# The encoder biases of a recommendation tower: high and low words in one product per bank

## The chip, the cores and the metric

The kernel runs as one program on all 8 cores of a Trainium2 chip, each core on 128 of the 1024 samples with the whole set of weights read from HBM. Its time is that of the slowest core, in device microseconds. The profile is of one execution, on the core that took longest.

## The reference

Two encoders of the same form ("r" and "i", real and imaginary) turn the dense input x (2048 columns) into four vectors of 512. Attention, an interference stage and a small top network follow. The change touches only the biases `b1` and `b2` here:

```python
def enc(W1, b1, g, be, W2, b2):
    h = jax.nn.gelu(_ln(x @ W1.T + b1, g, be), approximate=False)
    return (h @ W2.T + b2).reshape(Bsz, N, D)
sr = enc(er_W1, er_b1, er_g1, er_be1, er_W2, er_b2)
si = enc(ei_W1, ei_b1, ei_g1, ei_be1, ei_W2, ei_b2)
...
qr = heads(sr @ Wq_r.T + bq_r)
```

The four layers are 2048 by 2048 each, so each bias has 2048 values.

## The kernel before

**Weights.** The weights arrive as units of 128 rows by 2048 float32 words (1 MiB), in a fixed order: 16 units for each of W1 of r (`w1r`), W1 of i (`w1i`), W2 of r (`w2r`) and W2 of i (`w2i`), then 8 units of the attention's projections (`w_split`: the first is that of the values, V_R; the third, V_I), then x once more and 17 plain ones (`w_plain`). They go into six buffers `raw`. The queue of SP (SyncE) issues them one after another in program order, and from the seventh on it waits first for the buffer to be free, which is when DVE has made the low words of the unit that was in it (`released`).

**Two words.** TensorE multiplies in float32r, which holds fewer bits than float32. So each half unit is split: ACT copies it to float32r (`w_hi`, L379), DVE subtracts that from the original (`w_lo`, L659), and PE makes three products, high by high, high by low and low by high (`layer_unit`, L968). An output of 2048 columns fills four PSUM banks, and a layer uses either the low four or the high four.

**Biases.** `enc_bias` is 4 rows (one for each layer) by 2048. One DMA on SP's queue brings it between unit 4 and unit 5. In chunks of 512, ACT makes `bias_hi` (L390) and DVE `bias_lo` (L670) while units 8 to 11 pass. `sel` holds for each layer a 4 by 128 matrix that is 1 in the layer's row and 0 in the others; ACT makes it from `ident`. When the 16 units of a layer are done, `layer_bias` (L977) adds the bias to each of the four banks by two products: `sel` by the chunk of `bias_hi`, then `sel` by the chunk of `bias_lo`. Each has a contraction of 4 rows. After each bank it signals `g_done`.

**What follows the last bias.** In program order PE does: `layer_bias(1, 1)`; the first value projection, `values(0, 0)` (L1004); four groups of transposes, `turn_s(1, n)` (L954), that turn the fourth layer's output; then the other value projections and the query and key projections (L1017). The transposes read `z`, into which ACT copies the four banks (`s_copy(1, n)`, L438), and in ACT's program these copies stand behind the splitting of V_I. ACT then takes the result of `values(0, 0)` out of PSUM into `v_sb` (L443), converts the turned output into `hs` (L431), and takes out the next value results.

**Start.** POOL (GpSimd) writes `ident` (a memset and a select), writes `eps`, and issues three small DMAs (`vecs`, `cols`, `ids`) and four gathers. DVE makes `mask` (128 by 32) from `ident`: the value in row p and column b is 1 where p modulo 32 is b.

Of the kernel before, what the change touches and what calls it, by code (L numbers as in the profile page):

```python
# [19 lines left out]
ALU = mybir.AluOpType  # L20
ACT = mybir.ActivationFunctionType
AX = mybir.AxisListType
F32 = mybir.dt.float32
F32R = mybir.dt.float32r
# [4 lines left out]
P = 128  # L29
# [11 lines left out]
UNIT = HID  # L41
# [38 lines left out]
BIAS_AFTER = G1_R + 8  # L80
# [7 lines left out]

BQ_R, BQ_I, BK_R, BK_I, BV_R, BV_I, BO_R, BO_I, POST_G, POST_BE, B_TOP1 = range(11)
FILLS = 2 * N + 4 * DT  # L90

TURNS = (0, 2, 1, 3, 4, 5, 6, 7)
O_I_BANK = (0, 3, 1, 2)
# [21 lines left out]
def build_program(nc):  # L115
# [9 lines left out]
    enc_bias = dram("enc_bias", [4, UNIT])  # L125
# [18 lines left out]
    with ExitStack() as ctx:  # L144
        def sb(name, shape, dt=F32, scope=ctx):
            return scope.enter_context(nc.sbuf_tensor(name, shape, dt))
# [27 lines left out]
        with ExitStack() as early:  # L174
            w_hi = sb("w_hi", [P, WORDS, HALF], F32R, early)
            w_lo = sb("w_lo", [P, WORDS, HALF], F32R, early)


            with ExitStack() as same:
                o_t = sb("o_t", [P, 2, 2, DT, D], F32R, same)  # L180
            hs = sb("hs", [P, 4, UNIT], F32R, early)
            with ExitStack() as same:
                x_hi = sb("x_hi", [P, KT, P], F32R, same)
                x_lo = sb("x_lo", [P, KT, P], F32R, same)
            v_sb = sb("v_sb", [P, N, 2, D], F32, early)
            with ExitStack() as same:
                z = sb("z", [P, UNIT], F32, same)
                hb = sb("h_before_split", [P, UNIT], F32, same)
            att_tmp = sb("att_tmp", [P, N, N, P], F32, early)
            o_first = sb("o_first", [P, 4, N, P], F32, early)  # L190
            with ExitStack() as same:
                bias_raw = sb("bias_raw", [4, UNIT], F32, same)
                bias_hi = sb("bias_hi", [4, UNIT], F32R, same)
                bias_lo = sb("bias_lo", [4, UNIT], F32R, same)
            q_st = sb("q_st", [P, 2, 2, D], F32, early)
            k_st = sb("k_st", [P, 2, 2, 2, D], F32, early)
            with ExitStack() as same:
                sel = sb("sel", [4, 4, P], F32R, same)
            o_last = sb("o_last", [P, 4, N, P], F32, early)


# [33 lines left out]
        def bank(i):  # L235
            return (low_banks if i < 4 else high_banks)[:, (i % 4) * D:(i % 4 + 1) * D]
# [5 lines left out]
        names = """cols_loaded vecs_loaded ids_loaded bias_loaded rows_loaded gathered out_stored  # L242
            ident_step ident_made consts sel_ready neg_made
            x_hi_ready x_lo_ready w_hi_ready w_lo_ready w_used
            bias_hi_ready bias_lo_ready g_done var_ready std_ready norm_made z_ready z_turned gelu_made
            h_hi_ready h_lo_ready top_x_done x1_copied
            s_copied s_turned s_hi_ready s_lo_ready
            proj_done proj_free score_done score_free scored root_ready exp_in exp_ready att_done
# [61 lines left out]
        @block.sync  # L310
        def _(sp):
            def load_x(q):
                sp.dma_start(z[:, q * 512:(q + 1) * 512].rearrange("p (k b) -> p k b", k=4),
                             x_in[:, 4 * q:4 * q + 4, :]).then_inc(x_loaded[q], 16)

            load_x(0)
            for u in range(UNITS):
                if u >= RAW:
                    for signal, value in released(u - RAW):
                        sp.wait_ge(signal, value)  # L320
                start, end = HALF if u == 0 else 0, DT * TOP2 if u == TOP2W else UNIT
                if u == 0:
                    sp.dma_start(unit_raw(u)[:, 0:HALF], unit_source(u)[:, 0:HALF]).then_inc(first_half_loaded, 16)
                sp.dma_start(unit_raw(u)[:, start:end], unit_source(u)[:, start:end]).then_inc(raw_loaded[u % RAW], 16)
                if 1 <= u <= 3:
                    load_x(u)
                if u == 4:
                    sp.dma_start(bias_raw[:, :], enc_bias).then_inc(S["bias_loaded"], 16)
            sp.wait_ge(S["y_ready_out"], 1)
            sp.dma_start(out, y_out[:, :]).then_inc(S["out_stored"], 16)  # L330
            sp.wait_ge(S["out_stored"], 16)

        @block.gpsimd
        def _(pool):
            def mark_zeros(s):

                half, n = divmod(s, N)
                at = cols_of(half)
                first, k = pair_at(n)
                pool.wait_ge(S["n2_ready"], s + 1)  # L340
                pool.tensor_scalar(zero[:, n, at], cos[:, n, at], TINY, None, ALU.is_equal).then_inc(S["zero_made"], 1)
                if n:
                    pool.wait_ge(S["zero_made"], s + 1)
                    pool.tensor_tensor(pair_zero[:, first:first + k, at], zero[:, 0:n, at],
                                       zero[:, n:n + 1, at].broadcast_to([P, n, DH]), ALU.add).then_inc(S["pz_ready"], 1)

            pool.memset(ident[:, :], 0.0).then_inc(S["ident_step"], 1)
            pool.wait_ge(S["ident_step"], 1)
            pool.affine_select(out=ident[:, :], in_=ident[:, :], compare_op=ALU.not_equal, fill=1.0, base=0,
                               pattern=[[-1, P]], channel_multiplier=1).then_inc(S["ident_made"], 1)  # L350
            pool.memset(eps[:, :], EPS_LN).then_inc(S["consts"], 1)
            pool.dma_start(vecs[:, :, :], vecs_in).then_inc(S["vecs_loaded"], 16)
            pool.dma_start(cols[:, :, :], cols_in).then_inc(S["cols_loaded"], 16)
            pool.dma_start(ids[:, :], ids_in).then_inc(S["ids_loaded"], 16)
            pool.wait_ge(S["ids_loaded"], 16)
            for f in range(N):
                pool.indirect_dma_start(strength[:, f, :], None, tables[f],
                                        bass.IndirectOffsetOnAxis(ap=ids[:, f:f + 1], axis=0))\
                    .then_inc(S["gathered"], 16)

            pool.wait_ge(S["o_turned"], 8)
            pool.dma_start(rows[:, :], rows_in).then_inc(S["rows_loaded"], 16)
            for s in range(2 * N):
                mark_zeros(s)

        @block.scalar
        def _(act):
# [13 lines left out]
                act.copy(x_hi[:, 4 * q:4 * q + 4, :], z[:, q * 512:(q + 1) * 512].rearrange("p (k b) -> p k b", k=4))\  # L383
                   .then_inc(S["x_hi_ready"], 1)

            def bias_words(k):

                at = slice(k * 512, (k + 1) * 512)
                act.wait_ge(S["bias_loaded"], 16)
                act.copy(bias_hi[:, at], bias_raw[:, at]).then_inc(S["bias_hi_ready"], 1)  # L390
                if k < 3:
                    return
                act.wait_ge(S["ident_made"], 1)
                act.copy(sel[:, :, :], ident[0:4, 0:4].unsqueeze(2).broadcast_to([4, 4, P])).then_inc(S["sel_ready"], 1)

            def std(e):
                if e == 0:
# [140 lines left out]
            for u in range(V_I + 1):  # L538
                if u in (0, 1, 2, 3):
                    x_words(u)  # L540
                split_hi(u)
                if BIAS_AFTER <= u < BIAS_AFTER + 4:
                    bias_words(u - BIAS_AFTER)
                for e in range(2):
                    if u == STD_AFTER[e]:
                        std(e)
                    if Z_AFTER[e] <= u < Z_AFTER[e] + 4:
                        normalize(e, u - Z_AFTER[e])
                    if u in range(GELU_AFTER[e], GELU_AFTER[e] + 4 * GELU_EVERY, GELU_EVERY):
                        gelu_chunk(e, (u - GELU_AFTER[e]) // GELU_EVERY)  # L550
                if S_EVAC_AFTER <= u < S_EVAC_AFTER + N:
                    s_copy(0, u - S_EVAC_AFTER)
                if S_SPLIT_AFTER <= u < S_SPLIT_AFTER + N:
                    s_words(0, u - S_SPLIT_AFTER)
# [82 lines left out]
        def _(dve):  # L637
# [14 lines left out]
            c = Steps()  # L652
# [13 lines left out]

            def bias_rest(k):
                at = slice(k * 512, (k + 1) * 512)
                dve.wait_ge(S["bias_hi_ready"], k + 1)
                dve.tensor_tensor(bias_lo[:, at], bias_raw[:, at], bias_hi[:, at], ALU.subtract)\  # L670
                   .then_inc(S["bias_lo_ready"], 1)

            def stats(e, ks):
                for k in ks:
# [276 lines left out]
        def _(pe):  # L951
# [20 lines left out]
            def layer_bias(layer, e):  # L972
                pe.wait_ge(S["sel_ready"], 1)
                pe.wait_ge(S["bias_lo_ready"], 4)
                for c in range(4):
                    for rows_of in (bias_hi, bias_lo):
                        mm = pe.matmul(bank(4 * e + c), sel[:, 2 * layer + e, :], rows_of[:, c * 512:(c + 1) * 512],  # L977
                                       start=False, stop=rows_of is bias_lo)
                    mm.then_inc(S["g_done"], 1)

            def turn_z(e, k):
                if (e, k) == (0, 0):
# [369 lines left out]
```

## Time and profile before

| | |
|---|---|
| Time before, median of 3 runs | 467.38 us (464.74, 467.38, 467.90) |
| Time of the profiled execution | 470.45 us |
| Its span on the slowest core, core 2 | 468.6 us |
| Spans of the eight cores | 462.0 to 468.6 us |
| Granted TensorE clock, mean of each core | 0.964 to 0.989 of full speed |
| PE busy | 426.7 us, 91% |
| DVE busy | 317.4 us, 68% |
| ACT busy | 277.7 us, 59% |
| POOL busy | 23.2 us, 5% |
| Moved by DMA | 95.85 MB, mean 205 GB/s |

The profiled execution's time has 1.85 us outside its span. Busy shares are means over the whole span. The stages have different limits, so the views below are read stage by stage; the share of PE in particular counts matmuls that overlap in the pipeline.

### The profile page before, as it was taken

To read this page: it belongs to the slowest core of one execution; us is meant where nothing else is said; L and a number is where in the kernel's file an instruction comes from. 1 tells how busy PE (TensorE), PEld (TensorE's weight loads), DVE (VectorE), ACT (ScalarE), POOL (GpSimd) and SP (SyncE) were. 2 spreads that over 40 slices of the span, in tenths; PEclk is the share of its full clock that TensorE was granted. 3 is DMA by queue.
4 is the path that set the end of the run, shared out by engine and by line. 5 is a ranking of instruction groups with operands and counts; after the bars stand their busy time and mean duration, and the time that the engine had idled before them with its cause. 6 is when DMAs were issued, how large, how long until landed. Compare 5 with 4: busy or idle time off the path is not lost.

```text
span 468.6 us, 5111 instructions; the slowest of 8 cores (462.0 to 468.6 us)
## 1 busy us (share of the span) xinstructions
PE 426.7 (91%) x1938; PEld 340.8 (73%) x1938; DVE 317.4 (68%) x475; ACT 277.7 (59%) x399; POOL 23.2 (5%) x29
## 2 busy tenths in 40 slices
PE   2488989989999999999999999997979999999991
PEld 1365767867788777887688878774768888889971
DVE  2376977968995897886733697799882259548410
ACT  3365866899889997776758686751544322140430
POOL 2300000000000000000000000000000124131000
PEclk9999998999999998999999999998999999999996
DMA  7999999999999999999945022200095344210000
GB/s 189 272 335 301 348 333 343 327 342 328 329 343 339 338 323 341 339 337 336 339 162 182 0 90 91 90 1 1 10 287 196 115 156 179 92 45 1 1 0 0
DMA packets 14224, 95.85 MB, mean 205 GB/s; under 512 B 1876, under 2 KB 1892, under 8 KB 2932
## 3 DMA queue, kind: packets, MB, share of 16 engines
q1 hardware_dynamic: 13832, 94.94, 60.7%
q0 software_dynamic: 368, 0.59, 0.5%
q8 instruction: 15, 0.25, 0.2%
q14 instruction: 9, 0.07, 0.1%
HBM read 95.52 MB, written 0.00 MB: 204 GB/s over the span
## 4 chain that ended last, share of the span: by engine, by line
PE 40%; DMA 30%; DVE 17%; ACT 8%; issue 3%; SPq 0%; DVEq 0%; ACTq 0%
DMA raw<-w1r 11%; DMA raw<-w1i 7%; PE low_banks L1017 6%; DMA raw<-w2i 6%; DVE w_lo L659 6%; PE high_banks L1102 6%; PE high_banks L1108 6%; PE low_banks L1004 4%; DMA raw<-w_split 3%; DMA raw<-w2r 3%; PE high_banks L968 3%; PE low_banks L968 3%; ACT w_hi L379 3%; DVE att_tmp L767 2%; DVE w_att L753 2%
## 5 line engine op out<-in xcount | busy, mean ns | idle before, releaser
L659 DVE TENSOR_TENSOR w_lo<-raw,w_hi 128x1024 fp32r<-128x1024 f32 x144 | 169.6, 1220 | 60.5 <-ACT w_hi L379 60.2
L379 ACT CAST w_hi<-raw 128x1024 fp32r<-128x1024 f32 x144 | 143.3, 1047 | 45.5 <-DMA raw<-w1r 16.8
L968 PE MATMUL low_banks<-w_hi,x_hi 128*128 128x512 f32 x64 | 28.2, 441 | 20.4 <-DVE w_lo L659 20.2
L968 PE MATMUL high_banks<-w_hi,hs 128*128 128x512 f32 x128 | 42.2, 405 | 0.4 <-DVE w_lo L659 0.4
L968 PE MATMUL low_banks<-w_hi,hs 128*128 128x512 f32 x128 | 41.9, 400 | 0.5 <-DVE w_lo L659 0.5
L1017 PE MATMUL low_banks<-hs,w_hi 128*128 128x512 f32 x128 | 39.8, 392 | 0.0
L968 PEld LDWEIGHTS low_banks<-w_hi,x_hi 128*128 128x128 f32 x64 | 12.9, 201 | 29.0 <-DVE w_lo L659 15.0
L968 PEld LDWEIGHTS low_banks<-w_hi,hs 128*128 128x128 f32 x128 | 24.0, 188 | 7.9 <-DVE w_lo L659 2.4
L1102 PE MATMUL high_banks<-raw,a_re 128*128 128x256 f32 x128 | 29.0, 380 | 0.4 <-ACT a_re L494 0.4
L968 PEld LDWEIGHTS high_banks<-w_hi,hs 128*128 128x128 f32 x128 | 24.7, 193 | 6.4 <-DVE w_lo L659 0.8
L968 PE MATMUL high_banks<-w_hi,x_hi 128*128 128x512 f32 x64 | 26.8, 418 | 1.6 <-DVE w_lo L659 1.6
L1017 PEld LDWEIGHTS low_banks<-hs,w_hi 128*128 128x128 f32 x128 | 24.0, 188 | 4.9
L1102 PEld LDWEIGHTS high_banks<-raw,a_re 128*128 128x128 f32 x128 | 24.2, 190 | 3.9 <-issue 0.6
L968 PE MATMUL low_banks<-w_hi,x_lo 128*128 128x512 f32 x64 | 26.5, 414 | 0.0
L968 PE MATMUL low_banks<-w_lo,x_hi 128*128 128x512 f32 x64 | 26.5, 414 | 0.0
L508 ACT COPY ri<-high_banks 128x512 f32<-128x512 f32 x8 | 4.7, 586 | 35.9 <-PE high_banks L1108 35.9
L968 PE MATMUL high_banks<-w_hi,x_lo 128*128 128x512 f32 x64 | 25.8, 402 | 0.0
L968 PE MATMUL high_banks<-w_lo,hs 128*128 128x512 f32 x64 | 25.6, 400 | 0.0
L968 PE MATMUL high_banks<-w_lo,x_hi 128*128 128x512 f32 x64 | 25.6, 400 | 0.0
L968 PE MATMUL low_banks<-w_lo,hs 128*128 128x512 f32 x64 | 25.0, 391 | 0.0
L1017 PE MATMUL low_banks<-hs,w_lo 128*128 128x512 f32 x64 | 24.9, 389 | 0.0
L456 ACT ACTIVATE k_st<-low_banks,cols_sb 64x512 f32<-64x512 f32 x24 | 16.4, 685 | 8.2 <-PE low_banks L1017 8.0
(180 smaller groups left out, 740.4 us busy)
## 6 DMA issues: line engine op xcount, KB each, us to landing
raw<-w1i SPq DMA_DIRECT2D x16, 1024.0 KB, 15.4
raw<-w2r SPq DMA_DIRECT2D x16, 1024.0 KB, 13.6
raw<-w2i SPq DMA_DIRECT2D x16, 1024.0 KB, 15.2
raw<-w_plain SPq DMA_DIRECT2D x16, 1024.0 KB, 6.0
raw<-w1r SPq DMA_DIRECT2D x15, 1024.0 KB, 16.9
raw<-w_split SPq DMA_DIRECT2D x8, 1024.0 KB, 15.7
z<-x SPq DMA_DIRECT2D x4, 256.0 KB, 16.8
raw<-w1r SPq DMA_DIRECT2D x2, 512.0 KB, 7.0
```

What stands on the lines that cost most here:

```text
L379: act.copy(words(h)[0], unit_raw(u)[:, half * HALF:(half + 1) * HALF]).then_inc(S["w_hi_ready"], 1)
L456: return act.activation(dst[rows_out, :].rearrange("p (g n b) -> p g n b", g=GROUPS, n=N), src[rows_in, :].rearrange("p (n g b) -> p g n b ...
L508: act.copy(ri[:, :, n, cols_of(half)], bank(4 + s % 2).rearrange("p (j c) -> p j c", j=2))\
L659: dve.tensor_tensor(lo, unit_raw(u)[:, half * HALF:(half + 1) * HALF], hi, ALU.subtract)\
L753: a = c.step(dve.tensor_tensor(w_att[dst, n, :, 2 * ft:2 * ft + 2].rearrange("p m h -> p h m"), mag_g[src, g], inv_g[src, g].unsqueeze(2). ...
L767: b = c.step(dve.tensor_tensor(att_tmp[:, n].rearrange("p m (h d) -> p m h d", h=2), v, w, ALU.mult))
L968: mm = pe.matmul(bank(4 * e + c), x[a_][:, k, :], w[b_][:, chunk * 512:(chunk + 1) * 512], start=k + j == 0, stop=False)
L1004: mm = pe.matmul(fill_bank(f), s_of(part, a_)[:, kt, n * P:(n + 1) * P], w[b_][:, i * 512:(i + 1) * 512], start=kt + j == 0, stop=kt == 3 ...
L1017: mm = pe.matmul(fill_bank(f), w[a_][:, which, kt, :], s_of(part, b_)[:, kt, :], start=kt + j == 0, stop=kt == 3 and j == 2)
L1102: pe.matmul(int_place(s, part), a_re[:, kt, at], w[:, kt, :], start=part + kt == 0, stop=False)
L1108: mm = pe.matmul(int_place(s, part), a_[:, kt, at], w[:, kt, :], start=False, stop=part + kt == DT)
```

## The change

The two sets of words come to lie in one tile, `bias_words`, of 36 rows: the high words in rows 0 to 3, the low words in rows 32 to 35, and zeros in between. `sel` has 36 rows too and is made from `mask`, whose rows 0 to 3 and 32 to 35 both hold the identity in the first four columns. One product with a contraction of 36 rows then adds both parts, so that `layer_bias` issues 4 products in place of 8. For this, `bias_raw` also has 36 rows: POOL clears it at the start, SP waits for that (`bias_zeroed`), and then issues two DMAs of the same 4 rows, one into rows 0 to 3 and one into rows 32 to 35. ACT converts all 36 rows; DVE subtracts in rows 32 to 35 only.

```diff
-                bias_raw = sb("bias_raw", [4, UNIT], F32, same)
-                bias_hi = sb("bias_hi", [4, UNIT], F32R, same)
-                bias_lo = sb("bias_lo", [4, UNIT], F32R, same)
+                bias_raw = sb("bias_raw", [BIAS_ROWS, UNIT], F32, same)
+                bias_words = sb("bias_words", [BIAS_ROWS, UNIT], F32R, same)
...
-                sel = sb("sel", [4, 4, P], F32R, same)
+                sel = sb("sel", [BIAS_ROWS, 4, P], F32R, same)
...
                 if u == 4:
-                    sp.dma_start(bias_raw[:, :], enc_bias).then_inc(S["bias_loaded"], 16)
+                    sp.wait_ge(S["bias_zeroed"], 1)
+                    sp.dma_start(bias_raw[0:4, :], enc_bias).then_inc(S["bias_loaded"], 16)
+                    sp.dma_start(bias_raw[LOW_ROW:BIAS_ROWS, :], enc_bias).then_inc(S["bias_loaded"], 16)
...
+            pool.memset(bias_raw[:, :], 0.0).then_inc(S["bias_zeroed"], 1)
             pool.dma_start(vecs[:, :, :], vecs_in).then_inc(S["vecs_loaded"], 16)
...
-                act.wait_ge(S["bias_loaded"], 16)
-                act.copy(bias_hi[:, at], bias_raw[:, at]).then_inc(S["bias_hi_ready"], 1)
+                act.wait_ge(S["bias_loaded"], 32)
+                act.copy(bias_words[:, at], bias_raw[:, at]).then_inc(S["bias_hi_ready"], 1)
                 if k < 3:
                     return
-                act.wait_ge(S["ident_made"], 1)
-                act.copy(sel[:, :, :], ident[0:4, 0:4].unsqueeze(2).broadcast_to([4, 4, P])).then_inc(S["sel_ready"], 1)
+                act.copy(sel[:, :, :], mask[0:BIAS_ROWS, 0:4].unsqueeze(2).broadcast_to([BIAS_ROWS, 4, P]))\
+                   .then_inc(S["sel_ready"], 1)
...
+                low = bias_words[LOW_ROW:BIAS_ROWS, at]
                 dve.wait_ge(S["bias_hi_ready"], k + 1)
-                dve.tensor_tensor(bias_lo[:, at], bias_raw[:, at], bias_hi[:, at], ALU.subtract)\
-                   .then_inc(S["bias_lo_ready"], 1)
+                dve.tensor_tensor(low, bias_raw[LOW_ROW:BIAS_ROWS, at], low, ALU.subtract).then_inc(S["bias_lo_ready"], 1)
...
-                    for rows_of in (bias_hi, bias_lo):
-                        mm = pe.matmul(bank(4 * e + c), sel[:, 2 * layer + e, :], rows_of[:, c * 512:(c + 1) * 512],
-                                       start=False, stop=rows_of is bias_lo)
-                    mm.then_inc(S["g_done"], 1)
+                    pe.matmul(bank(4 * e + c), sel[:, 2 * layer + e, :], bias_words[:, c * 512:(c + 1) * 512],
+                              start=False, stop=True).then_inc(S["g_done"], 1)
```

On PE, at the end of the fourth encoder layer (`layer_bias(1, 1)`, the last of four such places), the program before reads:

```order
L968 MATMUL high_banks<-w_hi,hs 128x512
L977 MATMUL high_banks<-bias_hi,sel 128x512
L977 MATMUL high_banks<-bias_lo,sel 128x512
L977 MATMUL high_banks<-bias_hi,sel 128x512
L977 MATMUL high_banks<-bias_lo,sel 128x512
L977 MATMUL high_banks<-bias_hi,sel 128x512
L977 MATMUL high_banks<-bias_lo,sel 128x512
L977 MATMUL high_banks<-bias_hi,sel 128x512
L977 MATMUL high_banks<-bias_lo,sel 128x512
L1004 MATMUL low_banks<-w_hi,hs 128x512
```

The same place on PE after the change:

```order
L971 MATMUL high_banks<-w_lo,hs 128x512
L971 MATMUL high_banks<-w_hi,hs 128x512 x2
L971 MATMUL high_banks<-w_lo,hs 128x512
L971 MATMUL high_banks<-w_hi,hs 128x512
L979 MATMUL high_banks<-bias_words,sel 128x512 x4
L1005 MATMUL low_banks<-w_hi,hs 128x512
```

Four products have gone, and the value projection stands directly behind the four that are left.

On SP's queue at the start, where the biases stand between unit 4 (the row of `w1r` ahead of them) and unit 5, the program before reads:

```order
L324 DMA raw<-w1r 128x2048
L313 DMA z<-x 128x512
L324 DMA raw<-w1r 128x2048
L328 DMA bias_raw<-enc_bias 4x2048
L324 DMA raw<-w1r 128x2048
```

After the change, SP's queue and the wait in it:

```order
L324 DMA raw<-w1r 128x2048
L313 DMA z<-x 128x512
L324 DMA raw<-w1r 128x2048
L329 DMA bias_raw<-enc_bias 4x2048 [waits s_bias_zeroed]
L330 DMA bias_raw<-enc_bias 4x2048
L324 DMA raw<-w1r 128x2048
```

Unit 5 and every later load now stand behind one more DMA and behind a wait for POOL, whose program has one memset of 36 by 2048 more, ahead of its first DMA.

## Rows read from the trace of the kernel before

**Rows 1.** The page: DMA busy tenths in 40 slices, and GB/s.

```profile
DMA  7999999999999999999945022200095344210000
GB/s 189 272 335 301 348 333 343 327 342 328 329 343 339 338 323 341 339 337 336 339 162 182 0 90 91 90 1 1 10 287 196 115 156 179 92 45 1 1 0 0
```

**Rows 2.** Stretches of core 2: us, busy of each engine, clock, DMA, GB/s.

```profile
10.00:20.00 10.00, 4.83 (x11) 2.81 (x9) 2.00 (x3) 2.72 (x4) 3.89 (x4) 1.00 0.97 228
...
220.00:230.00 10.00, 8.88 (x36) 6.11 (x34) 8.25 (x8) 7.19 (x8) 0.00 (x0) 1.00 0.99 333
...
240.00:250.00 10.00, 10.00 (x46) 8.29 (x45) 3.53 (x4) 8.53 (x12) 0.00 (x0) 1.00 0.36 137
```

**Rows 3.** The stretch from 10 us on core 0, same columns.

```profile
10.00:20.00 10.00, 7.40 (x19) 5.40 (x18) 5.77 (x6) 4.95 (x7) 4.18 (x4) 0.88 0.99 362
```

**Rows 4.** Waits of ACT, 60 to 230 us: us in total, times, longest.

```profile
ACT w_hi L379 <- DMA raw<-w2i: 14.3, 14, 1.8
ACT w_hi L379 <- DMA raw<-w1i: 6.7, 7, 2.0
```

**Rows 5.** The chain that ended last: start us, us, what.

```profile
211.83 15.89 DMA raw<-w_split
...
230.28 2.12 PE high_banks L954 x16
232.40 8.20 PE low_banks L1004 x36
```

**Rows 6.** Timeline of PE, core 2, the fourth bias and after.

```profile
224.24 0.49 PE L977 MATMUL high_banks<-bias_hi,sel 4*128 4x512 f32 x1
...
225.97 0.38 PE L977 MATMUL high_banks<-bias_lo,sel 4*128 4x512 f32 x1
...
228.91 0.39 PE L1004 MATMUL low_banks<-w_hi,hs 128*128 128x512 f32 x1
230.28 2.12 PE L954 MATMUL high_banks<-ident,z 128*128 128x128 f32 x16 [0.98 <-ACT z L438]
```

**Rows 7.** Timeline of ACT, core 2, same place.

```profile
227.75 2.00 ACT L379 CAST w_hi<-raw 128x1024 fp32r<-128x1024 f32 x2 [0.48 <-DMA raw<-w_split]
229.65 2.04 ACT L438 COPY z<-high_banks 128x512 f32<-128x512 f32 x4
...
231.66 0.60 ACT L443 COPY v_sb<-low_banks 128x512 f32<-128x512 f32 x1
...
235.20 0.59 ACT L443 COPY v_sb<-low_banks 128x512 f32<-128x512 f32 x1 [0.98 <-PE low_banks L1004]
```

**Rows 8.** Timeline of all engines at the start, core 2.

```profile
0.73 0.20 POOL L347 MEMSET ident<- 128x128 f32 x1 [0.29 <-POOLq L1348]
...
1.43 0.09 POOL L351 MEMSET eps<- 128x1 f32 x1
...
4.60 0.62 ACT L383 CAST x_hi<-z 128x512 fp32r<-128x512 f32 x1 [2.58 <-DMA z<-x]
...
7.90 0.73 SPq L328 DMA_DIRECT2D bias_raw<-enc_bias  x1
8.67 0.35 SPq L324 DMA_DIRECT2D raw<-w1r  x1
```

**Rows 9.** The tile bias_raw: duration ns min/median/max, first and last start us.

```profile
L390 ACT CAST bias_hi<-bias_raw x4: 608/610/612, 46.4 to 55.6; 4x512 fp32r<-4x512 f32 x4
```

**Rows 10.** Timeline of PE, turn_s(1, n) on cores 0 and 1.

```profile
224.97 3.08 PE L954 MATMUL high_banks<-ident,z 128*128 128x128 f32 x16 [1.89 <-ACT z L438]
...
228.20 2.12 PE L954 MATMUL high_banks<-ident,z 128*128 128x128 f32 x16 [1.27 <-ACT z L438]
```

**Rows 11.** The stretch after that wait, core 0.

```profile
226.00:228.00 2.00, 2.00 (x11) 2.00 (x10) 0.53 (x1) 2.00 (x6) 0.00 (x0) 0.50 1.04 336
```

**Rows 12.** Timeline of ACT, v_sb on core 0.

```profile
226.35 0.60 ACT L443 COPY v_sb<-low_banks 128x512 f32<-128x512 f32 x1
...
231.40 0.59 ACT L443 COPY v_sb<-low_banks 128x512 f32<-128x512 f32 x1 [2.50 <-PE low_banks L1004]
```

More of the change, by code:

```diff
@@ L90 @@
 FILLS = 2 * N + 4 * DT
+LOW_ROW, BIAS_ROWS = 32, 36
 TURNS = (0, 2, 1, 3, 4, 5, 6, 7)
@@ L244, in build_program @@
             x_hi_ready x_lo_ready w_hi_ready w_lo_ready w_used
-            bias_hi_ready bias_lo_ready g_done var_ready std_ready norm_made z_ready z_turned gelu_made
+            bias_zeroed bias_hi_ready bias_lo_ready g_done var_ready std_ready norm_made z_ready z_turned gelu_made
             h_hi_ready h_lo_ready top_x_done x1_copied
@@ L384, in x_words, with bias_high @@
                    .then_inc(S["x_hi_ready"], 1)
-            def bias_words(k):
+            def bias_high(k):
                 at = slice(k * 512, (k + 1) * 512)
-                act.wait_ge(S["bias_loaded"], 16)
-                act.copy(bias_hi[:, at], bias_raw[:, at]).then_inc(S["bias_hi_ready"], 1)
+                act.wait_ge(S["bias_loaded"], 32)
+                act.copy(bias_words[:, at], bias_raw[:, at]).then_inc(S["bias_hi_ready"], 1)
                 if k < 3:
                     return
-                act.wait_ge(S["ident_made"], 1)
-                act.copy(sel[:, :, :], ident[0:4, 0:4].unsqueeze(2).broadcast_to([4, 4, P])).then_inc(S["sel_ready"], 1)
+                act.copy(sel[:, :, :], mask[0:BIAS_ROWS, 0:4].unsqueeze(2).broadcast_to([BIAS_ROWS, 4, P]))\
+                   .then_inc(S["sel_ready"], 1)
             def std(e):
@@ L542, in _ @@
                 if BIAS_AFTER <= u < BIAS_AFTER + 4:
-                    bias_words(u - BIAS_AFTER)
+                    bias_high(u - BIAS_AFTER)
                 for e in range(2):
```

## The prediction

> **What bounds the kernel now.** I first read the page's slices of DMA [rows 1]. From the second slice to the twentieth the DMA engines are busy for nine tenths or more, and the rate stays near 335 GB/s: the first half of the time is a stream of weights. The stretches say the same: 0.99 of the DMA's time at 333 GB/s from 220 to 230 us, against 0.36 from 240 us [rows 2]. PE looks just as full there, 8.88 of 10 us, so the share alone doesn't say which of the two is the limit. The waits do. From 60 to 230 us ACT waits for landing weights again and again (14 times for `w2i`, 14.3 us in all) [rows 4], and none of the longest waits of ACT there is for PE to give a word buffer back. PE is fed by ACT and DVE, and these are fed by the DMA. The chain of what ended last agrees: its last piece of the encoders is 15.89 us of a load of `w_split`; behind it come the transposes and then a PE that runs without a stop, from 232.40 us on [rows 5].
>
> So there are two regimes. Up to about 228 us the arrival of weights sets the time, and PE has slack. Behind it PE sets the time for some 60 us. The four bias places lie in the first. The last of them lies close to the border, so I read that border most closely.
>
> **What the change removes.** Eight bias products start between 224.24 and 225.97 us [rows 6], 7 steps in 1.73 us, so 0.247 us each. Four fewer take 0.99 us from PE at each of the four places, 3.95 us in all. Where does it go?
>
> At the first three places PE goes on to a unit that it can take only when the words are there. Being 1 us early there is being 1 us early to a wait: the loads run at the same rate and are not started by PE but by DVE's low words. I cost these at nothing. The cover is the DMA stream.
>
> At the fourth place PE goes on to `values(0, 0)`, whose last product starts at 228.91, and then waits 0.98 us for ACT's copy into `z` before its transposes begin at 230.28 [rows 6]. ACT's first copy (L438, 229.65 us) stands behind the splitting of V_I, which began at 227.75 after a wait for its DMA [rows 7]. The banks were complete when the last bias product ended, at about 226.35 us, so ACT doesn't wait for the bias: its copy is 3.3 us later than it could be. A bias that ends 1 us sooner moves `values(0, 0)` forward and makes the wait ahead of the transposes 0.98 + 0.99 = 1.97 us long. The transposes start when they did. Gain: nothing. The bound on the other side is that all 3.95 us come through, if PE were the limit at all four places.
>
> One product with 36 rows could cost more than one with 4. The nearest rows are products with 128 rows: the last of `values(0, 0)` has 0.39 us, and the bias products have 0.38 to 0.49 [rows 6]. I take the price per product as unchanged.
>
> **What it adds.** POOL's memset of 36 by 2048: the memset of 128 by 128 takes 0.20 us and the one of 128 by 1 takes 0.09 [rows 8], so 0.11 us for 127 more elements in a partition, 0.87 ns each, and 2048 give 1.8 us (lower bound 0.09 us, the price of any memset; at four times the rate it would be 7.1). It starts at about 1.5 us and so ends near 3.4 us. SP reaches the bias at 7.90 us [rows 8]: 4.5 us to spare, so the wait costs nothing. Queued behind it on SP are unit 5 and all later loads. Even at the four-fold price it would hold them by less than 1 us, with five units still in flight. POOL's three small DMAs slip by 1.8 us as well; nothing reads them before the first gelu, far into the stream.
>
> The second bias DMA costs SP another 0.73 us of issue [rows 8]. Unit 5 is issued at about 9.4 us instead of 8.67. The engines have the earlier units to move, so this is hidden. What is not hidden is its data, since it goes through the saturated engines. A unit of 1.05 MB takes 3.1 us at 333 GB/s, and each of 16 engines moves 8 of its 128 rows of 8 KB, so a row takes an engine 0.39 us. The four new rows are again 8 KB each. If spread evenly they cost 0.10 us (33 KB at 333 GB/s); if they fall on four engines, those four are 0.39 us later, and a unit is complete only with its last engine. I take the upper end, 0.4 us, because four rows of 8 KB are the same pieces as a unit's rows, for which I have the rate.
>
> The Trainium skill, page "DMA: Bandwidth & Descriptors", section "Why a DMA increments its semaphore by 16 and not by 1", says that a DMA is spread over as many engines, up to 16, as divide its slowest dimension, and that on the hardware queues these are the lowest-numbered; by that rule a transfer of 4 rows has 4 engines, and both copies of the bias have the same 4, which gives the upper end too. No row here shows single engines. It speaks against doubling this DMA, though only by 0.4 us.
>
> ACT converts 36 rows where it had 4: 610 ns [rows 9], and a copy of 128 rows by 512 to the same type took 0.62 us [rows 8], so at most 0.01 us more, five times. ACT needs the biases at 46.4 us [rows 9], and both DMAs are issued before 9.5. `sel` from `mask` instead of `ident`: `mask` was made in the first 2 us. DVE's subtraction has the same shape. All of this is nothing.
>
> **Sum.** PE's savings 0, memset and wait 0, DMA +0.4, conversions 0. Against the profiled execution: 470.45 + 0.4 = 470.85 us. It lies 3.07 us above the median of the runs, about their own spread (464.74 to 467.90), and nothing in the sum scales with that. So 467.38 + 0.4, about **467.8 us**.
>
> **Rivals.**
>
> *The longer wait costs the clock (slower than before).* On core 0 PE waits 1.89 us at the same place, its 16 transposes take 3.08 us, and the granted clock from 226 us is 0.50, so 1.2 GHz, the lower of its two levels [rows 10, 11]. On core 1, with a wait of 1.27 us, they take 2.12 us, as on core 2 with 0.98 [rows 6, 10]. The price is seen in the two copies into `v_sb`: 5.05 us apart on core 0 [rows 12], 3.54 on core 2 [rows 7], so 1.5 us, and there PE is the bound, so it stays. The change makes core 2's wait 1.97 us, longer than core 0's 1.89. It decides where the slowest core's wait passes from below some 1.3 us to above 1.9. Result: 467.4 + 0.4 + 1.5 = 469.3 us. For it: the lengths fall on the wrong side. Against it: how long core 2's wait is depends on when V_I lands, which differs by microseconds between the cores, and one pair of cores is little to go by. The Trainium skill, page "TensorE: Matmul & The Clock Gate", Part 1, says that the gate's default is the slow clock and that activity releases it; by that a longer idle time can only harm, as in this rival.
>
> *PE was the limit after all (faster).* PE is at 10 of 10 us in many stretches, and the chain has pieces of PE in the encoders too. If all four places came through: 467.4 - 3.95 + 0.4 = 463.8 us. Against it: the DMA stands at 0.99 in the same stretch [rows 2], and the 3.3 us between the last bias and ACT's copy.
>
> *The start falls out differently.* From 10 to 20 us core 0 has 362 GB/s and core 2 has 228 [rows 2, 3]. One core gets its first units faster than another; 134 GB/s over 10 us are 1.3 MB, 4.0 us of stream, and core 2 is among the last to end. The change shifts the loads of unit 5 and beyond by 0.7 us on every core, which could make this split better or worse. It gives 463.8 or 471.8 us. Nothing shows that 0.7 us decides it.
>
> *The change does not do what it says.* If the 36-row product took twice as long, nothing would be saved on PE, the wait would stay 0.98 us, and the time would again be 467.8 us. The total cannot tell this from the forecast; the profile can.
>
> **How the numbers follow.** Hidden savings and the small DMA price: 0.58, 467.8 us. The clock rival: 0.22, 469.3 us. PE as limit, whole or in part: 0.09, 463.8 us. The start: 0.08, half to each side. No saving by a slow product: 0.03, 467.8 us. The 80% range: the lower end goes towards the 463.8 us of the two gainful cases but leaves part of them out, 464.3; the upper is the clock rival with half a microsecond of the runs' own spread, 469.9. One per cent is 4.7 us, about what a measurement of this kernel can tell from no change. All the cases lie within it. What lies beyond is a gain and a favourable start together, or a bad start with the clock's fall: faster 0.04, within 0.93, slower 0.03.
>
> **What would show it.** Right: four bias products at each place, about 0.25 us apart, so four starts span 0.75 us; the wait ahead of L954 longer by about 1 us on each core where V_I's landing is unchanged; ACT's copy into `z` still directly behind the splitting of V_I; POOL's memset over by 3.5 us; SP's first bias DMA still at about 7.9 us. The clock rival would show a granted clock of 0.50 behind that wait on cores where it is now 1.00, and 3 us for the 16 transposes. Wrong: if a DMA landing for `w_split` were earlier by microseconds, the stream would not be what limits, or was started sooner by something that I cost at nothing; if SP sat waiting for POOL at 7.9 us, the memset's price is off.

## The result: 0.4% slower

The changed kernel takes 1.0040 times as long as the kernel before, 95% interval 1.0022 to 1.0058, some 1.9 us; the medians are 468.75 us and 466.19 us, of 20 runs each. Runs in which one die ran at a lower clock than the other are left out of this ratio and of all comparisons below, but not of the medians. The profiled execution took 469.73 us, with a span of 467.9 us on its slowest core, core 2.

**The change did what it says.** The tile of the bias words on core 2: duration in ns (min, median, max), then first and last start.

```profile
L979 PE MATMUL low_banks<-bias_words,sel x8: 392/393/493, 70.8 to 172.8; 36*128 36x512 f32 x8
L979 PE MATMUL high_banks<-bias_words,sel x8: 392/393/493, 122.2 to 220.7; 36*128 36x512 f32 x8
L393 ACT CAST bias_words<-bias_raw x4: 609/611/621, 46.2 to 55.7; 36x512 fp32r<-36x512 f32 x4
L674 DVE TENSOR_TENSOR bias_words<-bias_raw,bias_words x4: 681/681/681, 47.8 to 57.4; 4x512 fp32r<-4x512 f32 x4
```

A product with 36 rows takes 392 to 493 ns where the one with 4 took 382 to 492, and there are 16 instead of 32. The four of a place start within 0.80 us, or 0.27 us apart, against 0.247 with eight of them [rows 6]. ACT's copies of 36 rows take 611 ns against 610 [rows 9].

**The start.** The timeline of the first 12 us, core 2 (start, duration).

```profile
1.46 1.79 POOL L354 MEMSET bias_raw<- 36x2048 f32 x1
...
7.59 0.59 SPq L329 DMA_DIRECT2D bias_raw<-enc_bias  x1
8.22 0.26 SPq L330 DMA_DIRECT2D bias_raw<-enc_bias  x1
8.52 3.15 SPq L324 DMA_DIRECT2D raw<-w1r  x2
```

The memset is over at 3.25 us and SP doesn't wait for it at 7.59. The second DMA costs SP 0.26 us, and unit 5 is issued at 8.52, even before the 8.67 of the kernel before [rows 8].

**The fourth bias place.** PE on core 2, and ACT beside it.

```profile
219.87 1.20 PE L979 MATMUL high_banks<-bias_words,sel 36*128 36x512 f32 x4
221.00 0.50 PE L1005 MATMUL low_banks<-w_hi,hs 128*128 128x512 f32 x1
...
223.64 0.39 PE L1005 MATMUL low_banks<-w_hi,hs 128*128 128x512 f32 x1
226.93 3.67 PE L957 MATMUL high_banks<-ident,z 128*128 128x128 f32 x16 [2.90 <-ACT z L441]
```

```profile
224.41 1.99 ACT L382 CAST w_hi<-raw 128x1024 fp32r<-128x1024 f32 x2 [1.03 <-DMA raw<-w_split]
226.30 2.04 ACT L441 COPY z<-high_banks 128x512 f32<-128x512 f32 x4
...
228.32 0.61 ACT L446 COPY v_sb<-low_banks 128x512 f32<-128x512 f32 x1
...
234.60 0.59 ACT L446 COPY v_sb<-low_banks 128x512 f32<-128x512 f32 x1 [3.37 <-PE low_banks L1005]
```

PE now waits 2.90 us for the copy into `z`, against 0.98 before [rows 6]. The copy itself still stands directly behind the splitting of V_I. The 16 transposes take 3.67 us instead of 2.12, and the two copies into `v_sb` are 6.28 us apart instead of 3.54 [rows 7]. Stretches of core 2 (us, then busy time of PE, PEld, DVE, ACT, POOL; granted clock; DMA share; GB/s):

```profile
223.00:225.00 2.00, 1.03 (x5) 0.53 (x3) 1.82 (x2) 0.97 (x2) 0.00 (x0) 1.00 1.00 344
225.00:227.00 2.00, 0.07 (x1) 0.07 (x2) 1.52 (x2) 2.00 (x4) 0.00 (x0) 0.81 1.01 344
227.00:229.00 2.00, 2.00 (x10) 2.00 (x11) 0.84 (x1) 2.00 (x6) 0.00 (x0) 0.50 1.01 360
229.00:231.00 2.00, 2.00 (x10) 1.90 (x9) 1.55 (x3) 1.74 (x4) 0.00 (x0) 0.50 0.96 315
231.00:233.00 2.00, 2.00 (x7) 1.52 (x6) 0.95 (x2) 0.23 (x1) 0.00 (x0) 0.50 0.98 332
```

The clock falls to 0.50, which is 1.2 GHz, while PE waits, and stays there for some 6 us after PE is busy again. The chain of what ended last shows that these stretches lie on the path: it goes from the load of `w_split` to the transposes, and behind them PE's 36 value products take 9.40 us, where they took 8.20 [rows 5].

```profile
208.74 15.64 DMA raw<-w_split
...
226.93 3.67 PE high_banks L957 x16
230.61 9.40 PE low_banks L1005 x36
```

### The profile page after: what moved, and what is told of

Read it like the earlier page. It is cut to its first block, busy times and chain, and to the rows that moved or that the text cites. A ratio compares the mean times of both kernels' runs of the same rounds, so it can differ in the third digit from the quotient of the medians.

```text
span 467.9 us, 5081 instructions; the slowest of 8 cores (455.4 to 467.9 us)
## 1 busy us (share of the span) xinstructions
PE 425.5 (91%) x1922; PEld 339.8 (73%) x1922; DVE 318.0 (68%) x475; ACT 277.6 (59%) x399; POOL 25.3 (5%) x30
## 4 chain that ended last, share of the span: by engine, by line
PE 41%; DMA 24%; DVE 20%; ACT 9%; issue 3%; SPq 1%; DVEq 0%; ACTq 0%
DVE w_lo L662 8%; PE low_banks L1018 6%; DMA raw<-w2i 6%; PE high_banks L1103 6%; PE high_banks L1109 6%; DMA z<-x 4%; ACT w_hi L382 4%; PE low_banks L1005 4%; DMA raw<-w1r 4%; DMA raw<-w_split 3%; DMA raw<-w2r 3%; DMA raw<-w1i 3%; PE low_banks L971 3%; PE high_banks L971 3%; DVE att_tmp L770 2%
## 5 line engine op out<-in xcount | busy, mean ns | idle before, releaser
L971 PE MATMUL low_banks<-w_hi,hs 128*128 128x512 f32 x128 | 42.0, 400 | 1.5 <-DVE w_lo L662 1.5
L971 PE MATMUL high_banks<-w_hi,hs 128*128 128x512 f32 x128 | 41.1, 395 | 0.7 <-DVE w_lo L662 0.7
L1005 PE MATMUL low_banks<-w_hi,hs 128*128 128x512 f32 x64 | 21.8, 413 | 0.0
```

Source lines behind the costliest of these rows:

```text
L971: mm = pe.matmul(bank(4 * e + c), x[a_][:, k, :], w[b_][:, chunk * 512:(chunk + 1) * 512], start=k + j == 0, stop=False)
L1005: mm = pe.matmul(fill_bank(f), s_of(part, a_)[:, kt, n * P:(n + 1) * P], w[b_][:, i * 512:(i + 1) * 512], start=kt + j == 0, stop=kt == 3 ...
```

## The experiments

All kernels run on eight cores, with their own runs of the kernel before on the same chip. A time is that of the slowest of eight cores, so one unlucky core decides it. I therefore use a second measure too: the span averaged over the eight cores, and over the runs, less the same of the kernel before, with its standard error. The expectations for E1 to E4 were written for the time alone; those from E5 on name the mean span. The table has three more columns from the one profiled execution of each kernel: PE's wait ahead of the transposes over the eight cores; on how many of them the first two copies into `v_sb` are 5.0 us or more apart, the sign of a clock that fell behind that wait; and the clock lost from 3 us behind the fourth bias to 440 us, as the sum over stretches of length times (1 - granted clock), in us per core. The last is good to some 0.2 us, as the clock of a stretch has two decimals, and it also holds falls 90 us and more behind the transposes, so it isn't a measure of the wait alone: E8 has 3.4 with no late core. Expectations speak of theory A (the wait at the fourth place, through the clock) and theory B (the preparation of the words).

The row "before" rests on the one profile of the prediction, which is of a late execution: ACT's first copy into `z` starts at 226.1 us there, averaged over the cores, and at 222.4 to 224.5 us in the twelve other profiles. E1 and E6, which also have eight products at the fourth place, are the better partners for the waits. Averaged over the cores, PE waits 1.27 and 1.28 us there, and 2.29, 2.26 and 2.31 us in the changed kernel, E4 and E2, which have four: 1.0 us longer, as forecast.

| Kernel | Time ratio, 95% interval | Mean span, us | Wait, us | Late cores | Clock lost |
|---|---|---|---|---|---|
| before | 1 | 0 | none to 2.17 | 2 of 8 | 2.7 |
| changed | 1.0040 (1.0022 to 1.0058) | not known | 1.68 to 2.90 | 4 | 3.7 |
| E4 changed again | 1.0028 (1.0006 to 1.0049) | +0.87 ± 0.24 | 1.48 to 2.88 | 4 | 3.3 |
| E1 eight wide products | 1.0010 (0.9987 to 1.0033) | -0.19 ± 0.23 | 0.24 to 1.90 | 0 | 2.5 |
| E2 four narrow products | 1.0009 (0.9990 to 1.0028) | +0.84 ± 0.20 | 1.94 to 2.81 | 4 | 3.5 |
| E3 changed, wait filled | 1.0012 (0.9981 to 1.0042) | +0.16 ± 0.17 | none to 1.18 | 2 | 2.7 |
| E5 fourth place only | 1.0018 (0.9989 to 1.0047) | +0.39 ± 0.20 | none to 2.69 | 4 | 3.7 |
| E6 first three only | 1.0015 (0.9993 to 1.0037) | -0.08 ± 0.23 | 0.66 to 2.03 | 1 | 2.0 |
| E7 changed, two values first | 0.9934 (0.9910 to 0.9958) | -2.73 ± 0.29 | none | 0 | 1.1 |
| E11 the same again | 0.9928 (0.9881 to 0.9975) | -3.17 ± 0.46 | none | 0 | 0.9 |
| E8 before, two values first | 0.9978 (0.9961 to 0.9994) | -1.07 ± 0.19 | none | 0 | 3.4 |
| E9 eight wide, two values first | 0.9956 (0.9915 to 0.9997) | -1.78 ± 0.28 | none | 0 | 2.0 |
| E10 four narrow, two values first | 0.9926 (0.9883 to 0.9969) | -2.81 ± 0.31 | none to 0.06 | 0 | 2.0 |

**E1, the preparation without the saving.** The changed kernel with eight products of 36 rows per place again, every second one adding zeros. For these `sel` gets a fifth part, from column 4 of `mask`, whose 1 meets a row of zeros:

```diff
-    pe.matmul(bank(4 * e + c), sel[:, 2 * layer + e, :], bias_words[:, c * 512:(c + 1) * 512],
-              start=False, stop=True).then_inc(S["g_done"], 1)
+    picks = (2 * layer + e, 4) if True else (2 * layer + e,)
+    for pick in picks:
+        mm = pe.matmul(bank(4 * e + c), sel[:, pick, :], bias_words[:, c * 512:(c + 1) * 512],
+                       start=False, stop=pick == picks[-1])
+    mm.then_inc(S["g_done"], 1)
```

> The changed kernel with the eight bias products per place back: the same tile of 36 rows, the same memset, wait and two DMAs, and behind each bias product a second one of the same size whose sel is taken from column 4 of mask, so that it adds zeros. Theory A (what costs is the longer wait of PE ahead of the transposes behind the fourth bias, through the clock): PE's wait there is about 1 us shorter than in the changed kernel (1 to 2 us instead of 2 to 3 on the cores that end last), fewer cores show a granted clock of 0.50 behind it, and the time is that of the kernel before plus at most 0.1%. Theory B (what costs is the preparation: doubled DMA, memset, wait on SP): the time stays 0.3 to 0.5% above the kernel before.

No core is late, and the mean span is 0.19 ± 0.23 us below the kernel before. Against E4, which differs from it only in the number of products, E1 is lower by 1.06 ± 0.31 us in the mean span and by 1.17 ± 0.49 us in the mean of the times. Theory B falls as the main cause; the interval of the time alone would leave it 0.3%. E1 is not a clean measure of the preparation, though: against the kernel before it has wide products in place of narrow ones too, and the last section shows that the narrow ones have an effect on the clock.

**E2, the saving without the preparation.** The kernel before without its low products, so that the low words of the biases are missing from the result.

```diff
-                    for rows_of in (bias_hi, bias_lo):
+                    for rows_of in (bias_hi,):
...
-                                       start=False, stop=rows_of is bias_lo)
+                                       start=False, stop=True)
```

> The kernel before with only the product of the high words in each bank, so four products per place and none of the new tile, memset, wait or DMA. The low words of the biases are left out of the result. Theory A: about as slow as the changed kernel, 0.3 to 0.5% above the kernel before, with waits ahead of the transposes of 2 to 3 us and the clock at 0.50 behind them on about half of the cores. Theory B: equal to the kernel before within 0.1%.

The mean span is 0.84 ± 0.20 us above the kernel before, as in the changed kernel (E4), the waits are as long, and four cores are late. The time doesn't show it. Its ratio, 1.0009 with an interval from 0.9990 to 1.0028, misses what theory A had on record (0.3 to 0.5% above) and fits theory B (within 0.1%) as it stands; the mean of the times is 0.56 ± 0.36 us above the kernel before. So E2 counts for theory A by the mean span and by its profile. On core 3, its slowest, PE's 16 transposes behind a wait of 2.81 us take 2.96 us, and the clock falls to 0.50 during them:

```profile
227.74 2.96 PE L954 MATMUL high_banks<-ident,z 128*128 128x128 f32 x16 [2.81 <-ACT z L438]
```

```profile
226.00:228.00 2.00, 0.26 (x2) 0.26 (x3) 1.71 (x2) 2.00 (x4) 0.00 (x0) 1.00 1.00 344
228.00:230.00 2.00, 2.00 (x14) 1.86 (x13) 0.66 (x1) 2.00 (x6) 0.00 (x0) 0.66 1.00 348
230.00:232.00 2.00, 2.00 (x8) 1.71 (x7) 1.75 (x3) 1.69 (x4) 0.00 (x0) 0.50 1.04 336
```

So the loss in the mean span comes with doing fewer products and doesn't need the preparation: the changed kernel and E2, with four products each, differ by 0.02 ± 0.29 us.

**E3, the wait filled with work that nobody uses.**

```diff
             values(0, 0)
+            for _ in range(6):
+                pe.matmul(bank(3), sel[:, 3, :], bias_words[:, 0:512], start=True, stop=True)
```

> The changed kernel with six more products of 128 columns by 512 (1.4 us of PE) into a bank that nobody uses, between the first value projection and the transposes of the fourth layer. Theory A: the wait there shrinks by 1.4 us to 0.5 to 1.5 us, the clock stays at 1.00 behind it, the 16 transposes take 2.1 us on all cores, and the time is equal to or 0.1% below that of the kernel before. Theory B: no faster than the changed kernel.

The mean span falls from +0.87 to +0.16 us, by 0.71 ± 0.27 us, most of the loss; the ratio of the times, 1.0012, can't tell. The expectation that the clock stays up on all cores is missed: two are late, behind waits of 0.75 and 1.18 us. On core 2:

```profile
223.99 1.66 PE L1196 MATMUL low_banks<-bias_words,sel 36*128 36x512 f32 x6
226.39 3.31 PE L957 MATMUL high_banks<-ident,z 128*128 128x128 f32 x16 [0.75 <-ACT z L441]
```

**E4, the changed kernel again**, without an edit.

> The changed kernel once more, beside the three others on the same chip, as their reference. Both theories: 0.2 to 0.6% above the kernel before. Under theory A the cores with the clock at 0.50 behind the wait are those whose span behind the start of the transposes is longest, by 1 to 2.5 us.

The slowdown repeats: 1.0028, and four late cores. From the start of the transposes to the end, the late cores take 238.8 to 239.9 us, the others 235.9 to 238.6. The other kernels don't part so cleanly: over the 32 cores of the changed kernel, E2, E4 and E5 the late ones have 239.0 us on average (238.0 to 241.0) and the others 237.9 (235.9 to 239.7).

A long wait doesn't always cost the clock. Core 5 of the changed kernel's first profile takes one without a loss:

```profile
227.48 2.12 PE L957 MATMUL high_banks<-ident,z 128*128 128x128 f32 x16 [2.51 <-ACT z L441]
```

Over the kernels whose fourth place is short (changed, E2, E4, E5) 16 of 32 cores are late; over those where it is long and the value projections are unmoved (before, E1, E6) 3 of 24. By the length of the wait, over the same seven kernels: of the 26 cores with less than 1.89 us none is late, of the 30 with 1.89 us or more 19 are.

**E5 and E6, which place?** E5 is the kernel before with the low products left out at the fourth place only:

```diff
-                    for rows_of in (bias_hi, bias_lo):
+                    for rows_of in (bias_hi,) if layer == e == 1 else (bias_hi, bias_lo):
...
-                                       start=False, stop=rows_of is bias_lo)
+                                       start=False, stop=rows_of is bias_lo or layer == e == 1)
```

> The kernel before, with the four low products left out at the fourth bias place alone (the first three places keep eight; the low words of the last bias are left out of the result). Theory A, narrowed: the cost sits at the fourth place, where the wait ahead of the transposes grows by 1 us; the mean span over the cores is 0.6 to 1.0 us above the kernel before, as with four products at all places, and about half of the cores show the clock at 0.50 behind that wait. Rival: the cost comes from PE running 3 us ahead of its feed by then, from all four places; here it is 0.1 to 0.3 us.

E6 is the changed kernel with E1's eight products at the fourth place only:

```diff
-    picks = (2 * layer + e, 4) if True else (2 * layer + e,)
+    picks = (2 * layer + e, 4) if layer == e == 1 else (2 * layer + e,)
```

> The changed kernel with eight products at the fourth place (four real, four that add zeros) and four at the first three. Theory A, narrowed: as the kernel before, mean span over the cores within 0.3 us of it, clock at 0.50 behind the wait on a quarter of the cores or fewer. Rival (all places count alike): 0.5 to 0.8 us above it.

E6 gives -0.08 ± 0.23 us with one late core, E5 +0.39 ± 0.20 us with four. The late cores come with the fourth place, as theory A has it. E6 rules out its rival, in which all places count alike (0.5 to 0.8 us). The sizes are less clear: E5 is below the 0.6 us that I expected and nearer to its rival's 0.3, and between it and E6 lie 0.47 ± 0.26 us. That the whole loss sits at the fourth place is therefore not shown.

How much do the late cores explain? Their share is 16 of 32 with a short fourth place and 3 of 24 with a long one. A late core costs 1.5 us by its copies into `v_sb` [rows 7, 12], or 1.1 us by its time from the transposes to the end (239.0 against 237.9 us). From this I estimate 0.4 to 0.6 us on the mean span, where E2 lies 1.03 ± 0.28 us above E1. That is about half.

**E7 and E8, useful work in the wait.** If PE waits for ACT while a value projection is ready to run, the projection can go first. E7 does this in the changed kernel, E8 in the kernel before:

```diff
             values(0, 0)
+            values(0, 1)
             for n in range(N):
                 turn_s(1, n)
-            for n in range(1, N):
+            for n in range(2, N):
                 values(0, n)
```

> The changed kernel with the second value projection moved ahead of the transposes of the fourth layer, so that 2.7 us of useful products lie where PE waits for ACT. Theory A: the wait shrinks to below 0.3 us on nearly all cores, no clock is lost behind it, and the 1 us per core that the wait lasted is saved as well: 2 to 4 us below the changed kernel, 1 to 3 us (0.2 to 0.6%) below the kernel before. If PE were not what sets the time from there on, nothing would be gained.

> The kernel before with the same move of the second value projection. Theory A: the wait there is short already on some cores, and 2.7 us of products overfill it on them, so it gains less than in the changed kernel, 0.5 to 2 us; the changed kernel with the move is then 0.5 to 1 us faster than this one, because now the products that were saved at the fourth place lie on the path. Theory C (the saved products never reach the path): the two are equal.

E7 is 0.66% faster than the kernel before, and its repeat E11 0.72%; no other kernel here that adds the whole biases is as fast. PE and ACT of its core 2:

```profile
220.41 1.20 PE L979 MATMUL high_banks<-bias_words,sel 36*128 36x512 f32 x4
...
226.90 0.39 PE L1005 MATMUL low_banks<-w_hi,hs 128*128 128x512 f32 x1
227.13 1.91 PE L957 MATMUL high_banks<-ident,z 128*128 128x128 f32 x16
228.80 0.48 PE L1005 MATMUL low_banks<-w_hi,hs 128*128 128x512 f32 x1
```

```profile
226.28 2.04 ACT L441 COPY z<-high_banks 128x512 f32<-128x512 f32 x4
```

There is no bracket behind the transposes: PE doesn't wait. They start 0.85 us behind ACT's first copy, and the next value projection follows at once. E8 gains 1.07 us on the mean span and E7 2.73, so with the wait filled the change is worth 1.66 ± 0.31 us where it cost 0.9 before. I had expected 0.5 to 1 us.

**E9 to E11, why the change pays now.** E7 and E8 differ in the number of products and in their rows. E9 is E7 with E1's eight wide products; E10 is E8 with E2's four narrow ones; E11 is E7 again.

```diff
             values(0, 0)
+            values(0, 1)
...
+    picks = (2 * layer + e, 4) if True else (2 * layer + e,)   # E9 only
...
+                    for rows_of in (bias_hi,):     # E10 only
```

> The changed kernel with the second value projection ahead of the transposes and eight products of 36 rows per place (every second one adds zeros). It stands between the changed kernel with that move (four of 36 rows) and the kernel before with it (eight of 4 rows). Theory P (once the wait is filled, the four saved products at the fourth place lie on the path): 0.5 to 1.0 us slower in the mean span over the cores than the changed kernel with the move. Theory K (the difference between those two was that eight narrow products in a row cost the clock): within 0.3 us of the changed kernel with the move, and the clock stays at 1.00 behind all four bias places.

> The kernel before with the move and only the four high products of 4 rows per place (the low words of the biases are left out of the result). Theory P: as the changed kernel with the move, since it saves the same products. Theory K: as well, if four narrow products, 1 us, are too short to cost the clock; a fall of the clock behind a bias place on some cores would show that the narrow ones cost it even so.

> The changed kernel with the second value projection ahead of the transposes once more, as the reference for the two others on the same chip: 0.4 to 0.9% below the kernel before, no wait of PE ahead of the transposes on any core or one below 0.3 us, clock 1.00 behind it.

E9 is 1.39 ± 0.46 us above E11 in the mean span, and 1.03 ± 0.31 above E10; E10 and E11 are equal within the error. Theory P holds in kind: the saved products lie on the path now. The sizes lie above its 0.5 to 1.0 us, but within their errors of the 0.9 us that four products take from PE. On core 5, E9's next to slowest, the transposes start 2.9 us after ACT's first copy, so here PE sets the start and not ACT:

```profile
222.88 2.12 PE L981 MATMUL high_banks<-bias_words,sel 36*128 36x512 f32 x8
...
230.53 1.91 PE L957 MATMUL high_banks<-ident,z 128*128 128x128 f32 x16
```

```profile
227.65 2.04 ACT L441 COPY z<-high_banks 128x512 f32<-128x512 f32 x4
```

E8 to E9 (-1.07 to -1.78 us) suggests a part for theory K as well, but that is 0.71 ± 0.34 us across two chips. E11 rests on four runs and the kernel before beside it on nine, so these sizes are rough.

## Why the prediction was partly right

- **What bounds the kernel:** right. Up to about 227 us ACT waits for DMA, and the savings at the first three places vanish (E6: -0.08 ± 0.23 us). At the fourth the copy into `z` keeps its place behind V_I.
- **What is saved on PE:** four products fewer per place, as forecast, a wait 1.0 us longer at the fourth, and no gain from it. But an idle PE wasn't free.
- **The likeliest case failed in its price of the longer wait.** The sum had 0 for it, and the runs put a cost there: E2 has it in the mean span without the preparation, E3 takes most of it away by filling the wait. I gave the clock rival 0.22 and worked out 469.3 us, 1.9 us above the kernel before; measured are 1.9 us. That this agrees to the tenth is luck: 0.4 us of it was the DMA, which the runs don't show, and the other 1.5 us was for a slowest core that loses its clock every time, where about half of the cores lose it. The repeat E4 has 1.38 ± 0.41 us in the mean of the times.
- **The distance from 467.8 us is in part luck too.** It was reached from a median of three runs, 467.38 us; twenty give 466.19, so the base was 1.2 us too high and the change, +0.4 us against some 1.9, about 1.5 us too small.
- **The rival's point of decision held better than two cores gave reason to expect.** It had a wait of 1.3 us as safe and 1.9 as harmful. None of 26 cores below 1.89 us is late, and 19 of 30 from there on, so the long wait is a risk and not a certainty (core 5 above, with 2.51 us). The seven kernels of this count leave out E3, whose two late cores have waits of 0.75 and 1.18 us, behind the six products that nobody uses.
- **The DMA term of +0.4 us isn't borne out.** E1 has all of the preparation and stands at -0.19 ± 0.23 us, though with wide products in place of narrow ones. The cleaner pair is the changed kernel (E4) and E2, four products each, with and without the preparation: 0.02 ± 0.29 us. That is below 0.4 without excluding it. My upper end took engines that are late by one row to be late for good, which no run shows. By the rule on engines that the prediction cites from the Trainium skill, page "DMA: Bandwidth & Descriptors", section "Why a DMA increments its semaphore by 16 and not by 1", the upper end was the likely one; no run here shows single engines, and the totals don't show the cost.
- **Memset and wait:** right. The memset took 1.79 us against 1.8 worked out, and SP didn't wait for it. SP's second issue took 0.26 us, not 0.73.
- **PE as the limit, the start, a slow product:** no run shows one of them as the cause. Cores still differ in the start (230 GB/s on core 2 from 10 to 20 us, as before [rows 2]).

What stays open is why one core loses its clock behind the same wait and another doesn't, what makes up the half of the loss that the late cores don't explain, and how the 0.84 us of E2 divide among the places.

## What to carry to other kernels

Work saved on an engine that then waits for another isn't always free: look at what its clock does behind the longer wait, on all cores, before costing it at zero. The better use of such a wait is real work that is ready, put there by a change of order; here the saved products reached the path only then. Where the time is the maximum over eight cores, the mean span over the cores can tell causes apart that the time itself can't; it should be named as the measure before the runs, not after.

## What the runs showed of the hardware

**Products with 4 rows can cost the clock though PE is busy.** In the profile of the kernel before, the clock fell within 4 us of the start of one of the first three bias places on 13 of 24 occasions (three places, eight cores); in E8 on 13 and in E5 on 8 of 24. These three have eight products of 4 rows in a row there, about 2 us. In the ten other profiles (four products of 4 or 36 rows per place, or in E1 and E9 eight of 36 rows) it fell on none of 24 each. Stretches of core 2, before, whose eight narrow products begin at 72.0 us; PE is busy throughout:

```profile
72.00:74.00 2.00, 2.00 (x9) 1.39 (x8) 1.49 (x3) 1.30 (x2) 0.00 (x0) 1.00 1.04 324
74.00:76.00 2.00, 2.00 (x8) 1.54 (x8) 2.00 (x2) 0.70 (x1) 0.00 (x0) 0.82 1.06 369
76.00:78.00 2.00, 2.00 (x7) 1.54 (x6) 0.41 (x2) 1.34 (x2) 0.00 (x0) 0.50 0.92 315
```

And in E1, whose eight wide products begin at 71.6 us:

```profile
72.00:74.00 2.00, 2.00 (x10) 1.36 (x9) 1.36 (x2) 0.96 (x2) 0.00 (x0) 1.00 1.01 311
74.00:76.00 2.00, 2.00 (x10) 1.65 (x9) 1.88 (x2) 1.04 (x2) 0.00 (x0) 1.00 0.95 332
76.00:78.00 2.00, 2.00 (x10) 1.65 (x10) 0.82 (x2) 1.41 (x2) 0.00 (x0) 1.00 1.01 356
```

A product of 4 rows takes PE as long as one of 36 or 128, about 0.39 us in the profile, and eight of either width start 0.247 us apart; yet the clock falls behind eight of 4 rows and not behind eight of 36. Why, no run shows. In the encoders this is hidden behind the weights: the change removes these falls at the first three places, and E6 gains nothing that can be measured from it (-0.08 ± 0.23 us).
